# First layer norm on the 8 new rows of a strip, with the shared rows copied inside the buffers

**Profile.** How to read it: one execution, slowest core, us unless ns; L and a number is a source line. 1 busy time by engine, 2 the same in 40 slices (tenths; PEclk the granted TensorE clock), 3 DMA queues, 4 the chain that set the end, 5 groups by cost and what they waited for, 6 DMA issues and landing times.

```text
span 6667.5 us, 237137 instructions
## 1 busy us (share of the span) xinstructions
PE 5779.9 (87%) x93708; PEld 3639.9 (55%) x93708; DVE 5242.0 (79%) x8749; ACT 4031.7 (60%) x6382; POOL 2282.8 (34%) x1995
## 2 busy tenths in 40 slices
PE   5888888888888888888888888888888888888887
PEld 3555555555555555555555565555555555555554
DVE  5787787787878877878778778787787787777877
ACT  3666666565666665665656656666566666665665
POOL 1233243342333433423323334233233342332333
PEclk9999999999999999999999999999999999999998
DMA  4434434434344344344443443434434434344342
GB/s 79 79 72 80 75 73 83 73 75 79 73 79 77 73 81 75 74 81 70 80 76 74 80 76 73 85 68 80 76 74 80 76 71 86 69 78 78 74 80 50
DMA packets 358573, 505.63 MB, mean 76 GB/s; under 512 B 93864, under 2 KB 270585, under 8 KB 351650
## 3 DMA queue, kind: packets, MB, share of 16 engines
q1 hardware_dynamic: 357794, 492.95, 41.0%
HBM read 133.62 MB, written 50.33 MB: 28 GB/s over the span
## 4 chain that ended last, share of the span: by engine, by line
PE 40%; issue 23%; DVE 14%; POOL 14%; ACT 8%; SPq 1%; POOLq 0%; DVEq 0%; DMA 0%; ACTq 0%
PE ps L349 18%; POOL x_lo L1110 6%; DVE arena L998 5%; PE ps L612 5%; PE ps L561 3%; PE ps L632 3%; POOL arena L1118 3%; DVE mx L975 3%; PE ps L555 2%; POOL z L1126 2%; POOL y_sb L1130 2%; DVE r L1059 2%; PE ps L597 2%; ACT lnv L767 2%; PE ps L529 2%
## 5 line engine op out<-in xcount | busy, mean ns | idle before, releaser
L975 DVE TENSOR_REDUCE mx<-ps 128x3 f32<-128x432 f32 x2048 | 1162.0, 601 | 325.2 <-PE ps L484 306.9
L1126 POOL TENSOR_TENSOR z<-y,bq 96x512 f16<-96x512 f16 x256 | 289.1, 1129 | 3165.2 <-ACT y L883 3156.0
L1118 POOL TENSOR_TENSOR arena<-arena 128x448 f16<-128x448 f32 (+1 forms) x1024 | 1220.4, 1214 | 397.8 <-ACT arena L832 396.7
L832 ACT ACTIVATE arena<-ps 128x1152 f32<-128x1152 f32 (+1 forms) x1024 | 942.4, 969 | 618.3 <-PE ps L529 606.6
L998 DVE TENSOR_TENSOR arena<-arena 128x704 f16<-128x704 f32 (+1 forms) x1024 | 1157.7, 1173 | 149.5 <-ACT arena L832 142.9
L805 ACT CAST arena<-ps 96x512 f16<-96x512 f32 (+2 forms) x1216 | 725.7, 602 | 856.7 <-PE ps L349 820.0
L954 DVE TENSOR_TENSOR arena<-ps,arena 96x512 f16<-96x512 f32 (+2 forms) x1216 | 785.9, 671 | 403.6 <-ACT arena L805 403.2
L484 PEld LDWEIGHTS ps<-k_stack,q_stack 106*64 106x64 f16 x12288 | 425.0, 112 | 935.3 <-DVE mx L975 620.2
L484 PE MATMUL ps<-k_stack,q_stack 106*64 106x144 f16 x12288 | 706.2, 239 | 56.2 <-DVE mx L975 21.9
L767 ACT ACTIVATE lnv<-ps,eps 96x512 f32<-96x512 f32 (+1 forms) x711 | 462.5, 650 | 428.1 <-PE ps L632 237.2
L555 PE MATMUL ps<-v_left,arena 128*64 128x132 f16 x6144 | 503.4, 246 | 236.1 <-POOL arena L1118 146.1
(11 more groups left out here) (117 smaller groups left out, 11612.3 us busy)
## 6 DMA issues: line engine op xcount, KB each, us to landing
q_stack<-arena SPq DMA_DIRECT2D x1920, 64.0 KB, 2.3
k_stack<-arena SPq DMA_DIRECT2D x1152, 99.0 KB, 4.2
x_in<-in_x_strips SPq DMA_DIRECT2D x390, 192.0 KB, 2.5
x_res<-in_x_queries SPq DMA_DIRECT2D x64, 768.0 KB, 5.8
y_strips<-y_sb SPq DMA_DIRECT2D x256, 192.0 KB, 2.2
q_stack<-arena SPq DMA_DIRECT2D x768, 48.0 KB
v_left<-v_tmp SPq DMA_DIRECT2D x512, 51.0 KB, 2.0
x_in<-in_x_strips SPq DMA_DIRECT2D x65, 36.0 KB, 2.9
```

The costliest lines, as they stand in the source:

```text
L832: activation(p32[q % NPS][:, cols].rearrange("p (b n) -> p b n", b=len(banks)), ps[:, banks[0]:banks[0] + len(banks), 0:H * 64], ACT.Exp). ...
L975: nc.vector.tensor_reduce(mx[g][:, 0:H * MP[g]].rearrange("p (g b h j) -> p g b h j", b=2, h=3, j=jg) [:, k // jg, half, :, k % jg], ps[:, ...
L1118: tt(p_lo[q % NPS][:, cols], p32[q % NPS][:, cols], hi[:, cols], ALU.subtract)\
```

**Old kernel.**

- time, median of 3 runs: 6679.97 us
- the profiled execution, its own time: 6669.35 us
- span of the profile: 6667.5 us
- TensorE matmuls busy: 5779.9 us (87%)
- VectorE busy: 5242.0 us (79%)
- ScalarE busy: 4031.7 us (60%)
- GpSimd busy: 2282.8 us (34%)
- mean granted clock of TensorE: 0.938
- chain that ended last, by engine: PE 40%, issue 23%, DVE 14%, POOL 14%, ACT 8%

**Computes.**

```python
WS, OWS, PAD, HEADS, DH = 8, 12, 2, 6, 16

def _ln_c(v, eps=1e-6):                      # the first layer norm
    m = jnp.mean(v, axis=1, keepdims=True)
    s = jnp.var(v, axis=1, keepdims=True)
    return (v - m) / jnp.sqrt(s + eps)

def _L0_conv_ref(x, ...):
    nh, nw = (h // WS, w // WS)              # 32 x 32 windows per image
    qkv = einsum('oc,bchw->bohw', qkv_w, x) + qkv_b
    qs, ks, vs = split(qkv, 3, axis=1)
    qs = 8x8 windows of qs
    ks, vs = 12x12 windows of the padded ks, vs, at a stride of 8
    attn = softmax(qs * SCALE @ ks.T + rel_pos_emb(qs * SCALE))
    return proj_w @ (attn @ vs) + proj_b

x = x + _L0_conv_ref(_ln_c(x), ...)
t = _to_tokens(x)
t = t + _L0_ffn_ref(_ln_t(t), ...)           # quantized 96 -> 384 -> 96
x = _from_tokens(t, x)
```

**Patch.** The layer norm of a strip no longer covers all 12 rows. It runs on rows 4 to 11, in four chunks of 512 positions read and written with a stride (16 adjacent elements of every 24), and the padding columns at both ends are set to zero once. Rows 0 to 3 are the last four rows of the strip before; VectorE copies them within `x_hi` and `x_lo` (two copies, 96 x 1024 float16 each, 8 adjacent elements of every 24) after the first maxima of `max_ln1`. At the first strip of each of the two images the top rows are normalized instead, one chunk of 512 after the other; for the second image that is a strip of its own between two loops. The units of maxima are divided anew: 14 in the feed-forward stage, and 2, 4, 4, 4, 4 in `max_ln1`. The loads of `x_in` and the key projections still cover 3168 positions.

```diff
-LN1_N = [min(N, KT - c * N) for c in range(-(-KT // N))]
-NL = len(LN1_N)
+K_N = [min(N, KT - c * N) for c in range(-(-KT // N))]
+NK = len(K_N)
+NL = IMG // 2 // 32
+HALO = OWS - WS
...
-MF = 11
+MF = 14
+FRESH = IMG // WS
-FFN_F = (3, 1), (2, 1), (1, 2), (1, 2), (2, 2), (2, 2)
+FFN_F = (3, 1), (2, 1), (1, 2), (2, 2), (2, 3), (2, 3)
-STEP_UNITS = 3, 3, 3, 3, 3, 3, 3
+STEP_UNITS = 2, 4, 4, 4, 4
...
+        def new_rows(t, c):
+            return t.rearrange("p (b r c) -> p b (r c)", r=OWS, c=2)[:, 1 + 32 * c:33 + 32 * c, 2 * HALO:2 * OWS]
+        def top_rows(t, c):
+            return t.rearrange("p (b r c) -> p b (r c)", r=OWS, c=2)[:, 1 + 64 * c:65 + 64 * c, 0:2 * HALO]
+        def halo_of(t, first):
+            return t.rearrange("p (b r c) -> p b (r c)", r=OWS, c=2)[0:C, 1:1 + IMG // 2, 2 * first:2 * (first + HALO)]
+        def by_column(t, n):
+            return t.rearrange("p (b n) -> p b n", n=n)
-        LN_XC, LN_VAR = (4, 5, 6, 4, 5, 6, 7), 3
-        MT_BANK, MT_AT = (7, 2), 4
+        LN_XC, LN_VAR = (4, 5, 6, 7), 3
+        MT_BANK, MT_AT = (4, 2), 3
...
 # TensorE
+            def ln_center(b, c):
+                mm(ps[0:C, LN_XC[c], :], center[:, :], new_rows(x_in[:, :], c), start=True, stop=True)\
                     .then_inc(ln_xc, 1)
...
+            def ln_top_rows(k):
+                for n in range(2 * k, 2 * k + 2):
+                    pe.wait_ge(fr_lo, n)
+                    mm(ps[0:C, LN_XC[0], :], center[:, :], top_rows(x_in[:, :], n % 2), start=True, stop=True)\
+                        .then_inc(fr_xc, 1)
+                    pe.wait_ge(fr_sq, n + 1)
+                    mm(ps[0:C, LN_VAR, :], mean[:, :], sq[:, 0, :], start=True, stop=True).then_inc(fr_var, 1)
+                pe.wait_ge(fr_lo, 2 * k + 2)
...
                 ln_center(b, 1)
-                ln_variance(b, 0)
-                for t in range(1, NL):
-                    if t == MT_AT and last_ffn is not None:
+                for t in range(1, NL + 1):
+                    ln_variance(b, t - 1)
+                    for u in step_units(t):
+                        pair_max(a, u)
+                    if t + 1 == MT_AT:
+                        pe.wait_ge(ln_xn, nth(b, NL, 1))
+                        transpose_maxima(a, 0)
+                    if t + 1 == NL - 1 and last_ffn is not None:
                         pe.wait_ge(f_y16, nth(last_ffn, NQ, NQ))
-                    if t == MT_AT:
-                        transpose_maxima(a, 0)
-                    u, *more = step_units(t)
-                    pair_max(a, u)
                     if t + 1 < NL:
                         ln_center(b, t + 1)
-                    pair_max(a, more[0])
-                    ln_variance(b, t)
-                    for u in more[1:]:
-                        pair_max(a, u)
...
 # ScalarE
+                    if c == 0 and not fresh:
+                        act.wait_ge(halo_hi, nth(b, 1, -skipped))
+                    copy(new_rows(x_hi[0:C, :], c), by_column(xn[:, c % 2, :], 16)).then_inc(ln_hi, 1)
...
 # VectorE
+            def halo(a):
+                dve.wait_ge(v_psum, nth(a, VC, VC))
+                for t, done in ((x_hi, halo_hi), (x_lo, halo_lo)):
+                    nc.vector.tensor_copy(halo_of(t[:, :], 0), halo_of(t[:, :], WS)).then_inc(done, 1)
...
-            def max_ln1(a):
+            def max_ln1(a, fresh=False):
+                if fresh:
+                    ln_top_rows(1)
                 for u in step_units(0):
                     pair_max(a, u)
-                for t in range(1, NL):
-                    u, *more = step_units(t)
-                    pair_max(a, u)
+                if not fresh:
+                    halo(a)
+                for t in range(1, NL + 1):
+                    for u in step_units(t):
+                        pair_max(a, u)
                     ln_chunk(a + 1, t - 1)
...
 # GpSimd
+            def ln1(b, fresh=False, skipped=0):
+                if not fresh:
+                    pool.wait_ge(halo_lo, nth(b, 1, -skipped))
                 for c in range(NL):
+                    pool.wait_ge(ln_hi, nth(b, NL, c + 1))
+                    tt(new_rows(x_lo[0:C, :], c), by_column(xn[:, c % 2, :], 16), new_rows(x_hi[0:C, :], c),
                        ALU.subtract).then_inc(ln_lo, 1)
...
+            with nc.Fori(0, FRESH - 2, engines=[mybir.EngineType.PE], hint_back_edge=True) as i:
+                strip(i)
+            strip(FRESH - 2, fresh=True)
+            with nc.Fori(FRESH - 1, STRIPS - 1, engines=[mybir.EngineType.PE], hint_back_edge=True) as i:
+                strip(i)
```

More of the change, by code:

```diff
@@ L50 @@
 VG = 34
-LN1_N = [min(N, KT - c * N) for c in range(-(-KT // N))]
-NL = len(LN1_N)
+K_N = [min(N, KT - c * N) for c in range(-(-KT // N))]
+NK = len(K_N)
+NL = IMG // 2 // 32
+HALO = OWS - WS
 NQ = TOK // N
-NP = NQ + NL + 2 * NQ
+NP = NQ + NK + 2 * NQ
 PAIRS = NW // 2
@@ L172, in metaformer @@
             sem, ("ln_xc", "ln_sq", "ln_var", "ln_log", "ln_rstd", "ln_xn", "ln_hi", "ln_lo"))
+        halo_hi, halo_lo = map(sem, ("halo_hi", "halo_lo"))
+        fr_xc, fr_sq, fr_var, fr_log, fr_rstd, fr_xn, fr_hi, fr_lo = map(
+            sem, ("fr_xc", "fr_sq", "fr_var", "fr_log", "fr_rstd", "fr_xn", "fr_hi", "fr_lo"))
         pj_psum, pj_hi, pj_lo = map(sem, ("pj_psum", "pj_hi", "pj_lo"))
@@ L209, in proj_bank @@
         def proj_bank(c):
-            return PROJ_BANKS[c % 8] if c < NQ + NL else V_BANK[(c - NQ - NL) % 2]
+            return PROJ_BANKS[c % 8] if c < NQ + NK else V_BANK[(c - NQ - NK) % 2]
         def chunk_in(bank):
-            return max(c for c in range(NQ + NL) if proj_bank(c) == bank)
+            return max(c for c in range(NQ + NK) if proj_bank(c) == bank)
         N_LOADS = 15
@@ L251, in _ @@
                 sp.dma_start(dst, src).then_inc(w_loaded, 16)
-            for c in range(NL):
-                cols = slice(c * N, c * N + LN1_N[c])
+            for c in range(NK):
+                cols = slice(c * N, c * N + K_N[c])
                 sp.dma_start(x_in[0:C, cols], x_strips[0, :, cols]).then_inc(x_loaded, 16)
@@ L377, in ln_variance @@
                     pe.wait_ge(ln_log, nth(b, NL, c))
-                n = LN1_N[c]
-                mm(ps[0:C, LN_VAR, 0:n], mean[:, :], sq[:, c % 2, 0:n], start=True, stop=True).then_inc(ln_var, 1)
+                mm(ps[0:C, LN_VAR, :], mean[:, :], sq[:, c % 2, :], start=True, stop=True).then_inc(ln_var, 1)
+            def ln_top_rows(k):
[6 more added lines that the diff above has]
+                pe.wait_ge(fr_lo, 2 * k + 2)
             def ln1_first():
-                pe.wait_ge(x_loaded, 16 * NL)
+                pe.wait_ge(x_loaded, 16 * NK)
+                ln_top_rows(0)
                 for t in range(NL + 1):
                     if t < NL:
-                        ln_center(0, t, after_maxima=False)
+                        ln_center(0, t)
                     if t >= 1:
@@ L401, in proj_chunk @@
                     pe.wait_ge(pv_out, nth(a - 1, QUADS, QUADS))
-                elif c in (NQ + NL, NQ + NL + 1):
+                elif c in (NQ + NK, NQ + NK + 1):
                     pe.wait_ge(pj_lo, nth(a, NP, chunk_in(proj_bank(c)) + 1))
-                elif c > NQ + NL:
+                elif c > NQ + NK:
                     pe.wait_ge(pj_lo, nth(a, NP, c - 1))
@@ L408, in proj_chunk @@
                 b = proj_bank(c)
-                if c < NL:
-                    o, n = c * N, LN1_N[c]
+                if c < NK:
+                    o, n = c * N, K_N[c]
                     last = three(ps[0:C, b, 0:n], wqkv_hi[:, 1, :], wqkv_lo[:, 1, :],
                                  x_hi[:, o:o + n], x_lo[:, o:o + n])
-                elif c < NQ + NL:
-                    pairs = slice(32 * (c - NL), 32 * (c - NL) + 32)
+                elif c < NQ + NK:
+                    pairs = slice(32 * (c - NK), 32 * (c - NK) + 32)
                     last = three(ps[0:C, b, :], wqkv_hi[:, 0, :], wqkv_lo[:, 0, :], xh_q[:, pairs], xl_q[:, pairs])
-                elif c < 2 * NQ + NL:
+                elif c < 2 * NQ + NK:
                     for k in range(2):
-                        r = 2 * (c - NQ - NL) + k
+                        r = 2 * (c - NQ - NK) + k
                         last = three(ps[0:H * OWS, b, 256 * k:256 * k + 256], wlh_hi[:, r, :], wlh_lo[:, r, :],
@@ L421, in proj_chunk @@
                 else:
-                    par, yc = divmod(c - 2 * NQ - NL, 2)
+                    par, yc = divmod(c - 2 * NQ - NK, 2)
                     for k in range(4):
@@ L461, in filler @@
                 if k < 2 * NQ:
-                    proj_chunk(a, NQ + NL + k)
+                    proj_chunk(a, NQ + NK + k)
                 elif k < 2 * NQ + VC:
@@ L491, in transpose_maxima, with max_ln1 @@
                 nc.tensor.transpose(ps[0:C, MT_BANK[g], 0:128], mx[g][:, :], ident[:, :]).then_inc(mT_psum, 1)
-            def max_ln1(a, last_ffn=None):
+            def max_ln1(a, last_ffn=None, fresh=False):
```

(131 more changed lines are left out.)

15 lines of the change are left out of this document (6 added, 9 removed).

**Outcome.** The kernel now needs 5.4% more time.

The changed kernel takes 7032.68 us (median of 4 runs, 7016.39 to 7043.08) against 6677.63 us of the kernel before beside it: a ratio of 1.0535, 95% interval 1.0522 to 1.0547. It is slower by 355 us, 5.6 us for each of 63 strips.

What follows compares the result with a forecast made beforehand. TensorE was taken as the limit in the norm; 3.5 us gained less 1.7 lost gives 1.8 us per strip, 113 us over 63 strips, less about 24 for top rows: 6590 us, 8 in 10 between 6530 and 6655.

Steps and rivals of the forecast that it cites:

- The three chunks go and TensorE sets a rhythm of 3.4 us.: Layer norm with maxima: three chunks less free about 5.2 us of TensorE; a step takes 3.4 us, VectorE needing 3.0.
- The first exponential comes 3.5 us earlier.: End of the norm: three 3.4 us steps and a 4 us tail bring attention's first exponential from 3113.70 to 3110.2 us.
- Three reductions moved into the feed-forward stage cost 1.7 us, paid in full on VectorE.: Feed-forward stage, VectorE busy 16.80 of 19 us: three more reductions add about 1.7 us per strip.
- My way to end slower: VectorE becomes the limit: copies above 1.5 us, slower strided casts, units holding TensorE 1 us each; about 6750 us; slower 0.08.
- The copies cost little.: Two row copies on VectorE, 0.6 to 1.1 us each, fall mostly into its 1.54 us wait ahead of the second step.
- The top rows give back about 24 us.: First strip of each image: top rows normalized one chunk after the other, twice, lose about 24 us in all.

**Why the prediction was wrong.**

The main cause: a third unit of maxima (six matmuls on TensorE, then one reduction on VectorE) placed behind VectorE's relu-and-cast block of the feed-forward stage, with only two PSUM banks for the maxima, holds TensorE's queue twice per strip for about 3 us. The placement of 14 maxima in that stage alone, put into the old kernel, cost 436 us (ratio 1.0653). With one unit in each of the two steps moved to ahead of the block, same count and same work, the changed kernel fell from 7033 to 6527 us, from 5.35% slower to 2.2% faster.

- **"The three chunks go and TensorE sets a rhythm of 3.4 us."** Right in the length: a step took 3.35 us, and the steps of the norm fell from 16.4 to 12.0 us (12.9 with the 11 maxima of before in the feed-forward stage). The reason holds only in part, since TensorE itself stood 0.33 us in a step for VectorE's reductions. The new norm with the old 11 maxima is 1.6% faster.
- **"The first exponential comes 3.5 us earlier."** Right in kind and too small. Counted from the start of the first variance matmul (medians) it was 18.75 us before and 14.3 us after in the first loop, 4.5 us earlier; the strip of the timelines, where the granted clock was 0.50 up to 3122 us, shows 15.06 (3119.97 to 3135.03). In the second loop it was 16.9 us: over half was lost again at the branch.
- **"Three reductions moved into the feed-forward stage cost 1.7 us, paid in full on VectorE."** This is the step that failed. It priced the units by busy time and not by their place in two in-order queues that are tied by two banks. Feed-forward stage and head of the norm grew from 29.9 to 38.4 us, 8.5 us per strip. It was wrong in both directions: in a place where they don't block, the three units cost about 0.3 us, and the kernel with them (6527 us) was 46 us faster than with the old 11 maxima (6573 us). VectorE's idle time took most of them in: 3.9 us in this stretch before, 2.7 with the three units well placed, 8.5 in the changed kernel. My way to end slower did name units that hold TensorE on two banks, but at 1 us each; one blocked unit cost 3 us (3.21 and 2.95), and everything behind it waited too: the hidden matmuls, ScalarE's cast (its wait for them rose from 128.7 to 662.1 us over the span), then VectorE's relu, which waited 1.7 us for that cast over the span before and 143.6 us after.
- **The clock adds to it.** The prediction had no term for it. In the 26 us stretch with the waits the granted clock was 0.68, and from 3109 to 3122 us 0.50, after TensorE had stood idle for 3.2 and 2.95 us. There a float32 matmul of 512 columns took 1.9 us instead of 1.1, part of the 2.5 us by which the head of the norm grew. The clock wasn't full in this place before either: from the first centring matmul of the feed-forward stage to the first variance of the norm it was 0.89 in the median strip, then 0.82 and 0.79 in the two loops of the changed kernel, and 0.89 again with the two units moved, where the head was 4.3 us. With the same instructions TensorE was busy 5630.5 us in the changed kernel and 5466.5 us with the two units moved. So 164 of the 482 us between the two spans are matmuls that took longer, and 318 are idle time.
- **"The copies cost little."** Right, and they were cheaper than the 0.6 to 1.1 us forecast: 0.41 us each, in idle time.
- **"The top rows give back about 24 us."** Close: the first attention started 10.4 us later, and the single strip took 121.7 us, 15 more than the first loop's strips beside it and 19 more than a strip before. That is 26 to 30 us in all.
- **The split of the loop was not counted.** In the second loop TensorE's branch back took 3.1 to 3.8 us in all strips but one, against 0.36 before, and the strip 108.5 us against 106.4 in the first. With the two units moved ahead, shifting the loop by 145 instructions brought the branch from 3.1 to 4.4 us down to 0.36 to 0.67 us. In the changed kernel's trace every one of these 31 branches, the odd one of 1.68 us too, ends 2.3 to 2.9 us after a packet of the instruction queue began; the branches of 0.36 us were over before the next such packet, which began about 1.0 us or more behind their start. That a long branch waited for such a packet is my reading of these distances; the trace doesn't name what a branch waits for. In the kernel before, splitting TensorE's loop alone cost 50 us, but inside attention and not at the branch, and why is open. That the place of the loop matters is shown; which position is good is not, nor why a shift of 145 instructions was enough, and I didn't try others.

Sum, by the mean strips: 30 strips of the first loop at +4.1 us, 31 of the second at +6.2 us, 19 us for the single strip and 10 us at the start make 344 of the 347 us by which the span grew. The last strip of the second loop, which has no branch back behind it, adds 3.

**What to carry to other kernels.**

When work is moved between stages, don't price it by busy time alone: write down both in-order queues at the place where it goes, and count the buffers between them. Here, with two banks, a third unit on TensorE waited 3.21 and 2.95 us for VectorE's queue up to the reduction of the first, because VectorE had its block of 3.8 us there (3097.27 to 3101.1), and the hidden matmuls behind it in TensorE's queue waited as well. Put the extra unit ahead of such a block: there it waited 0.19 us. When a loop body is copied, look at the branch and at the "issue" waits of every copy, since equal code took 98.9 to 99.2 us a strip in one place and 100.5 us in another.

**What the runs showed of the hardware.**

- A float16 copy of 96 x 1024 elements with 8 adjacent ones of every 24 took 0.41 us on VectorE. Writing casts and differences with 16 adjacent elements of every 24 took what the contiguous ones of the kernel before did: 0.61 us against 0.60 on ScalarE and 1.15 us both times on GpSimd for 96 x 512.
- The second loop's branch back to the same code took 3.1 to 4.4 us, and 0.36 to 0.67 us with the loop shifted by 145 instructions in the instruction stream. The 31 long branches of the changed kernel ended 2.3 to 2.9 us after a packet of the instruction queue had begun.
- 145 instructions on TensorE that only wait for semaphores, all satisfied already, stood about 0.1 us apart in the trace and made the single strip 15.5 us longer (134.3 us instead of 118.8).
